# Three attention layers on one core: the narrow steps' input transpose moved ahead of the first scores, probability copies on one engine, null key's sums moved

## The edit

On TensorE and ScalarE the narrow steps' `input_t` gets no head number; it is issued at the start of the step instead: on TensorE ahead of the first scores, on ScalarE between the first lot's probability copies and its exponentials. TensorE's transpose then waits for three of the four query copies of the running step instead of all four. In narrow steps ScalarE makes all copies of transposed probabilities (VectorE made two of eight). In the first layer the null key's products (GpSimd) and sums (VectorE) are made in steps 4 and 6, the sums at head 14 of the same step; before, products in 4 and 5 and sums in 5 and 6 at head 4.

```diff
-TENSOR_AT_NARROW = dict(input_t=0, project_kvn=2, project_q=(2, 4), r_wide=(6, 7), null_weights_t=8,
+TENSOR_AT_NARROW = dict(input_t=None, project_kvn=2, project_q=(2, 4), r_wide=(6, 7), null_weights_t=8,
...
-SCALAR_AT_NARROW = dict(input_t=0, raw_queries=(3, 5), r_wide=(6, 7), queries_t=(12, 13, 14, 15))
+SCALAR_AT_NARROW = dict(input_t=None, raw_queries=(3, 5), r_wide=(6, 7), queries_t=(12, 13, 14, 15))
...
 def on_vector(i):
 
-    return i % 4 == 3
+    return lot(i)[1] == 1 and i % 4 == 3
...
-                if layer == 0 and s in (4, 5):
-                    null_products(s - 3)
+                if layer == 0 and s in (4, 6):
+                    null_products(s // 2 - 1)
...
                             if not on_vector(j):
                                 copy_probs(layer, j)
+                        if h == 0 and places["input_t"] is None and m.exists():
+                            input_t(m)
                         exponentials(layer, i)
...
-                    if layer == 0 and s in (5, 6) and h == 4:
-                        null_table(s - 4)
+                    if layer == 0 and s in (4, 6) and h == 14:
+                        null_table(s // 2 - 1)
...
             def input_t(m):
                 pe.wait_ge(xn_ready, m.count(1, 1))
                 if m.layer is not None:
-                    pe.wait_ge(q_ready, m.count(GROUPS, 0))
+                    pe.wait_ge(q_ready, m.count(GROUPS, -1))
                 pe.transpose(misc[0][:, 0:P], xn[:], ident[:]).then_inc(xn_t_ps, 1)
...
                 before = Step(layer, s - 1) if s >= 1 else None
+                if places["input_t"] is None and m.exists():
+                    input_t(m)
                 for i, k, h in heads_of(s):
                     if k == lot(i)[0]:
                         scores(layer, i)
```

## What the kernel has to compute

```python
x = x + moe(x, cond)                      # 8 experts, top 2, and a shared one
for layer in range(3):
    xn = layernorm(x) * g_in
    q = (xn @ Wq).reshape(2, 512, 16, 64) # 16 query heads
    k, v = split(xn @ Wkv)                # one key and value head, plus a null key and value
    # layers 2 and 3: q and k l2-normalised and scaled, bias from a small position network
    sim = q @ k.T + bias                  # causal and key mask
    attn = softmax(sim)
    x = x + layernorm((attn @ v) @ Wo) * g_out
return x
```

## Baseline

| | before |
|---|---|
| time, median of 3 | 663.49 us |
| profiled execution, its own time / span | 663.9 us / 662.1 us |
| TensorE busy | 612.9 us (93%) |
| VectorE busy | 503.7 us (76%) |
| ScalarE busy | 465.5 us (70%) |
| GpSimd busy | 322.0 us (49%) |
| chain that ended last | TensorE 66%, VectorE 13%, ScalarE 9%, issue 9% |

### Its profile

The page is one execution under the profiler, slowest core; times in us unless marked ns, Lnnn a source line. Parts: engine busy times, 40 slices in busy tenths (PEclk is TensorE's granted clock), DMA queues, the critical chain, the costliest instruction groups (busy, mean ns, idle before and its releaser), DMA issues.

```text
span 662.1 us, 13854 instructions
## 1 busy us (share of the span) xinstructions
PE 612.9 (93%) x4190; PEld 459.0 (69%) x4190; DVE 503.7 (76%) x1783; ACT 465.5 (70%) x1321; POOL 322.0 (49%) x388
## 2 busy tenths in 40 slices
PE   6988889999989999888999999999888999999995
PEld 2557667777767778666776777777666777777774
DVE  3665278796887867898888797777898888787773
ACT  1523677778758777678777868777777876877862
POOL 3142255255344153777566456363786656546200
PEclk8898999999999999999999999999999999999999
DMA  6810315999976001500000000000000000000000
GB/s 135 233 69 1 91 37 156 174 102 225 198 104 255 1 1 60 196 1 2 0 1 2 1 1 2 1 1 1 2 1 6 5 6 1 5 5 1 5 2 8
DMA packets 26920, 34.82 MB, mean 53 GB/s; under 512 B 4816, under 2 KB 15440, under 8 KB 26848
## 3 DMA queue, kind: packets, MB, share of 16 engines
q1 hardware_dynamic: 21424, 25.01, 11.7%
q10 hardware_dynamic: 5424, 8.93, 10.6%
HBM read 25.03 MB, written 8.91 MB: 51 GB/s over the span
## 4 chain that ended last, share of the span: by engine, by line
PE 66%; DVE 13%; ACT 9%; issue 9%; SPq 1%; DMA 1%; POOL 0%; DVEq 0%; POOLq 0%; ACTq 0%
PE bank L1213 52%; PE bank L1399 11%; ACT probs L692 4%; DVE probs L1027 3%; PE bank L1441 2%; DVE denom L1051 1%; ACT probs_t L706 1%; ACT q_stack L675 1%; DVE o_t L1064 1%; ACT o_t L683 1%; DVE probs_t L1036 1%; DMA bias<-in_sw_up 1%; ACT q_raw L666 1%; PE bank L1447 1%; DVE neg_max L1027 1%
## 5 line engine op out<-in xcount | busy, mean ns | idle before, releaser
L1027 DVE CUSTOM_DVE_ANT_0 probs<-bank,bias,neg_null 128x128 f32<-128x128 f32 (+3 forms) x384 | 202.8, 547 | 82.2 <-PE bank L1213 76.7
L692 ACT ACTIVATE probs<-probs,neg_max 128x128 f32<-128x128 f32 (+3 forms) x384 | 215.5, 564 | 67.1 <-DVE neg_max L1027 65.3
L706 ACT COPY probs_t<-bank 128x512 f32<-128x512 f32 (+2 forms) x216 | 111.3, 517 | 65.2 <-PE bank L1399 64.3
L1213 PE MATMUL bank<-keys,q_stack 128*128 128x128 f32 (+3 forms) x384 | 153.9, 413 | 1.7 <-issue 1.3
L1399 PE MATMUL bank<-ident,probs 128*128 128x128 f32 x960 | 152.4, 273 | 1.2 <-ACT probs_t L706 0.6
L1213 PE MATMUL bank<-probs_t,values 128*64 128x256 f32 x960 | 124.6, 389 | 12.3 <-DVE o_t L1064 8.9
L1399 PEld LDWEIGHTS bank<-ident,probs 128*128 128x128 f32 x960 | 116.1, 140 | 19.0 <-issue 2.0
L1213 PE MATMUL bank<-keys,q_ones 128*128 128x128 f32 (+3 forms) x384 | 119.2, 323 | 0.0
L1213 PEld LDWEIGHTS bank<-probs_t,values 128*64 128x64 f32 x960 | 61.2, 136 | 49.2 <-issue 20.1
L1213 PEld LDWEIGHTS bank<-keys,q_stack 128*128 128x128 f32 x384 | 73.7, 192 | 29.3 <-issue 24.2
L1213 PEld LDWEIGHTS bank<-keys,q_ones 128*128 128x128 f32 x384 | 73.4, 191 | 10.8 <-issue 10.8
(11 more groups left out here) (154 smaller groups left out, 900.5 us busy)
## 6 DMA issues: line engine op xcount, KB each, us to landing
rel_bias<-m_bias ACTq DMA_DIRECT2D x2, 4096.0 KB, 47.4
bias<-rel_bias SPq DMA_DIRECT2D x2, 4096.0 KB, 14.0
bias<-in_attn_bias SPq DMA_DIRECT2D x1, 4096.0 KB, 40.6
bias<-in_attn_bias SPq DMA_DIRECT2D x1, 3072.0 KB, 30.1
bias<-in_attn_bias SPq DMA_DIRECT2D x1, 2048.0 KB, 9.7
bias<-in_attn_bias SPq DMA_DIRECT2D x1, 1024.0 KB, 11.9
w_q<-in_w_q SPq DMA_DIRECT2D x1, 1024.0 KB, 5.3
x_res<-in_x SPq DMA_DIRECT2D x2, 256.0 KB, 6.8
```

What stands on the lines that cost most here:

```text
L692: act.activation(probs[:, i % RING, cols], probs[:, i % RING, cols], ACT.Exp, bias=neg_max[:, s % BATCH, h:h + 1], scale=-1.0, accum_out=s ...
L706: act.copy(probs_t[:, i % T_RING, 0:n * w], probs_t_bank[i % 2][:, 0:n * w]).then_inc(copied_scalar, 1)
L1027: dve.tensor_tensor_reduce(probs[:, i % RING, cols], scores_ps[i % 2][:, cols], part[:, h, :], -1.0, neg_null[:, s % BATCH, h:h + 1], ALU. ...
L1213: return pe.matmul(to, stationary, moving, start=start, stop=stop, skip_group_check=True)
```

## Forecast, written ahead of the run

The prediction took VectorE to set the pace in the narrow steps. Copies 5.6 us gained, projection wait 3.1 gained, hold before the scores 4.9 lost: 3.8 us net, 663.5 to 659.7 us, range 653 to 667.

## Timing with the edit

Run time went up by 2.1%.

The changed kernel takes 676.4 us (median of eight runs, 674.77 to 678.08) against 662.81 us of the kernel before (eight runs; its first three gave 663.49): the ratio is 1.0207, with a 95% interval of 1.019 to 1.0224. It is slower by about 2%; 659.7 us had been forecast, between 653 and 667.

What follows compares the result with a forecast made beforehand.

Steps and rivals of the forecast that it cites:

- the first scores would wait 0.54 us for the normalised input: Narrow steps following a narrow one: input done at 300.62 us, scores began at 300.08; nine holds, 4.9 us lost.
- 3.1 us back for the wait for the transposed input: TensorE before the key and value projection: idle 0.52 us goes away in twelve narrow steps, at most 6.2, half counted.
- the copies 5.6 us: Twelve narrow steps: two probability copies leave VectorE, 0.33 and 0.60 us on the chain, 11.2 us in all, half counted.
- The rival reading: Narrow steps: ScalarE's added copies delay its exponentials by what VectorE gains; no chance of its own given.
- the null key's sums at nothing: First layer only: the sums happen twice in the whole run, so moving them was priced at nothing.
- The way to a slower kernel that the prediction named, 668.4 us: Narrow steps: copies gain nothing, projection wait moves before scores, 4.9 us hold remains; slower by over 0.2% had chance 0.23.

## Review

### Why the prediction was wrong

The main cause of the loss is the new place of the input's transpose. It waits for ScalarE's third query copy, and the first scores, with all that follows them in TensorE's order, wait behind it: 12.5 us in eleven steps, up to 1.7 us at a time. With the transpose put back behind the first scores, and the rest of the change kept, the kernel took 657.0 us instead of 676.4. In the traced executions the narrow steps account for 15.6 us of this, in two parts. With the waits filled by useless transposes (669.4 us in all) the narrow steps are 5.7 us shorter: that is the half clock which TensorE was granted for a while in steps with the new waits. The other 9.9 us stay and are what the order costs, up to 1.8 us of it a half clock near 84 us that the filling did not remove. What is left of the 19.4 us is not shown to be the change's: the changed kernel was run in an earlier series, in which the kernel before took 0.9 us longer, and its traced execution lost 2.95 us ahead of VectorE's first normalisation and 1.6 us in the last output projection, where the two kernels do the same work.

- **The prediction held that the first scores would wait 0.54 us for the normalised input, in the nine narrow steps that follow a narrow one, 4.9 us in all.** This is the step that failed. The transpose has two conditions, and only VectorE's was priced. The other, the copy that frees the PSUM bank, was eased by the change from four copies to three, and the third still comes last. TensorE waited 9.1 us in those nine steps, 0.20 to 1.39 us each, and another 3.4 us at the two boundaries from a wide to a narrow step, 1.70 and 1.68, which the prediction left out. In the narrow steps the normalised input is done only shortly before the copy, in the second layer's third step at 309.10 against 309.13 us. With that copy made ahead of the last exponentials the kernel took 662.7 us; the normalised input then ended the waits in eight of the nine steps, 0.32 to 1.13 us and 6.4 us in all. So the priced wait exists, below the other one, and was itself sized too small: the 0.54 us were counted from the start of the first scores at 300.08 us, ahead of which TensorE had already been idle for 0.26. In the third layer, at full clock, the order cost 3.65 us, and the early copy gave back 1.63 of them.

- **The prediction counted 3.1 us back for the wait for the transposed input, at most 6.2.** Before, that wait stood for 4.5 us in all. It does go, and it softens the loss: in the third layer the new waits come to 1.68 + 0.95 + 0.96 + 1.38 = 4.97 us, and the steps are 3.65 us longer than with the transpose put back. Exchanging a short wait behind the scores for a longer one in front of them was a bad trade.

- **The prediction had no term for the clock.** A granted clock of 1.00 in two steps of the kernel before was taken as given. With the new waits it did not hold everywhere: in the second layer the clock fell to 0.50, that is from 2.4 to 1.2 GHz, for some 10 us, and the narrow steps took 3.64 us more than with the waits filled. The Trainium skill, "TensorE: Matmul & The Clock Gate", Part 1, says that the clock gate has these two rates and sets them by how busy the engine has lately been; the traces agree, with 1.00 and 0.50 as the only lasting levels, and with the falls gone near 130 and 284 us where the idle time was filled.

- **The prediction gave the copies 5.6 us, with half of VectorE's relief counted.** The sign was right, the size half of that. With the transpose put back, the steps of the second and third layer became about 1.3 and 1.4 us shorter than before, the first layer's narrow ones none, 2.7 us in all. VectorE's idle time grew instead: it was busy more than the others in these steps, yet much of what it did was not what ended last. The rival reading, that ScalarE's added copies would cost what VectorE gains, fell too, since that kernel beats the one before (ratio 0.9937).

- **The prediction priced the null key's sums at nothing.** They brought about 1.1 us: with the transpose put back the first layer's sixth step went from 28.12 to 26.10 us, the seventh from 28.24 to 29.17.

- **The way to a slower kernel that the prediction named, 668.4 us,** had the place in front of the scores right and the size again wrong, for it rested on the same 0.54 us; its other half, copies that give nothing, did not come about.

### What to carry to other kernels

When an instruction moves to the front of an in-order queue, list every condition it waits for and find in the trace, at the new place and at each kind of boundary, which of them ends last; everything behind it waits as long, ready or not. Idle time of TensorE can cost more than itself when the granted clock falls too: in the second layer waits of 4.25 us in all came with steps 7.30 us longer than with the transpose put back. So look at the clock in windows of 1 us and not only at its mean. A change with several parts can hide a gain in a loss: the copies and sums alone made this kernel faster, and only splitting the change showed it.

### What the runs showed of the hardware

That the clock falls is not settled by one wait alone. The boundary into the second layer and that into the third have the same timeline in the changed kernel, with the same waits of 1.70 and 1.68 us; in the second layer the clock fell at 284.2 us, some 20 us after the boundary and right after a wait of 0.78 us that the kernel before has nearly as long (0.68 us) without a fall; in the third it did not fall, though the wait of 0.78 us stands there as well. What decided between the two stays open. The last output projection shows the same. It stands behind a wait of 1.32 us in the changed kernel and with the transpose put back; in the first trace the clock then fell to half, in the second it did not until the projection was over:

```profile
666.32 3.63 PE L1215 MATMUL bank<-w_o,o_t 128*128 128x128 f32 x16 [1.32 <-DVE null_wt L1070]
```

```profile
648.09 2.02 PE L1215 MATMUL bank<-w_o,o_t 128*128 128x128 f32 x16 [1.32 <-DVE null_wt L1070]
```

The change does not touch this place, so a fall there cost 1.6 us and came and went without a cause in the edit.

The time that the null key's sums gave back goes with a meeting of VectorE and GpSimd that is gone. Before, GpSimd's product and VectorE's cast of the keys met; after, the cast runs alone:

```profile
190.47 2.38 POOL L478 TENSOR_TENSOR q_n<-w_q,null_kl 128x1024 f32<-128x1024 f32 x1
...
190.69 2.25 DVE L983 CAST k_split<-k_n 128x128 fp32r<-128x128 f32 x1
```

```profile
193.58 0.23 DVE L985 CAST k_split<-k_n 128x128 fp32r<-128x128 f32 x1
```

The cast that takes 0.23 us alone took 2.25 us and ended 0.09 us after GpSimd's instruction; the step is shorter by 28.12 - 26.10 = 2.02 us, just what the cast lost. The Trainium skill, "SBUF — State Buffer", "Who interferes with whom", says that these two engines share a pair of ports and that, when an instruction of VectorE needs it as well (a cast can), the one that starts first holds it for its whole instruction while the other is blocked; these rows agree. No run here moved the sums alone, so their share of 1.1 us is read from the step lengths and not shown by an experiment of its own.
